# Four PSUM banks for gate and up, and a quotient whose squares stay in SBUF and whose factor and gate GpSimd applies

### What is the reference?

```python
# B = 4, T = 512, C = 512, inner width 1408
ek = exp(min(k, 30)); ekv = ek * v
n, d = scan(ekv), scan(ek)          # a = a*decay + x, forward (f) and reverse (b) in time
euk = exp(min(u + k, 30))
num = nf + nb - ekv + euk * v
den = df + db - ek + euk
base = sigmoid(r) * num / max(den, 1e-8) * (0.8 + 0.2 * tf)

x = x + rmsnorm((silu(base0 @ Wg) * (base0 @ Wu)) @ Wd)   # layer 0: base0 from r = x
x1 = x                                                    # layer 1: r = x1
xf = layernorm(base1) * gamma + beta
tile = argmax of sign(xf) . tile signatures, within the best cluster
out = x1 + spline of the 8 channels of that tile
```

### Which lines change?

Gate and up go round four banks (0, 1, 2 and the quotient's former bank 6). Both squares now stay in SBUF. GpSimd multiplies the gate into the numerator (first layer) and then the first square; VectorE is left with one operation per step. ScalarE adds 1 to the gate's tanh and makes the seed with an exponential of the denominator's bits. In the rows of y, x1 is VectorE's first instruction, and ScalarE takes its seed and exponentials after the tanh of x1. At the end, the ranges are turned between table look-ups.

```diff
-        FB, Y0, YB, TR0 = 3, 3, 2, 4
-        own_ps, work_ps = ps[:, 5, :], ps[:, 6, :]
+        FFN_BANKS = (0, 1, 2, 6)
+        FB, Y0, YB, TR0 = 3, 3, 2, 4
+        own_ps = ps[:, 5, :]
...
-            return ps[:, (2 * j + part) % FB, :]
+            return ps[:, FFN_BANKS[(2 * j + part) % len(FFN_BANKS)], :]
...
# GpSimd, seeded(k)
+                if l == 0:
+                    g.wait_ge(s["gate_raised"], based_at[(b, m)] + 1)
+                    g.tensor_tensor(G[:, i, 1, :], G[:, i, 1, :], xTb[:, m, :], ALU.mult).then_inc(s["numerator_gated"], 1)
...
+            def factored(k):
+                i = k % 2
+                g.wait_ge(s["numerator_seeded"], k + 1)
+                g.wait_ge(s["factor_squared"], 2 * k + 1)
+                g.tensor_tensor(G[:, i, 1, :], G[:, i, 1, :], F[:, i, 0, :], ALU.mult).then_inc(s["numerator_factored"], 1)
...
# GpSimd, a pair
+                    if mixing(b, j)[2] is not None:
+                        factored(mixing(b, j)[2])
                     g.wait_ge(s["hidden_high"], e + 1)
                     g.tensor_tensor(h_lo[:, j, :], Tg[:, j % 2, :], h_hi[:, j, :], ALU.subtract).then_inc(s["hidden_low"], 1)
...
# ScalarE
-                a.activation(F[:, i, 0, :].bitcast(i32), G[:, i, 0, :].bitcast(i32), ACT.Copy, scale=-1.0, bias=SEED)
+                a.activation(F[:, i, 0, :], G[:, i, 0, :].bitcast(i32), ACT.Exp, scale=SEED_SCALE, bias=SEED_BIAS)
...
-                for (sl, tt, _), dst in zip(factors, (work_ps, F[:, i, 0, :])):
+                for (scale, bias), dst in zip(SQUARES, (F[:, i, 0, :], EU[:, i, :])):
...
                 a.activation(xTb[:, m, :], xTb[:, m, :], ACT.Tanh, scale=0.5)
+                a.activation(xTb[:, m, :], xTb[:, m, :], ACT.Identity, bias=1.0).then_inc(s["gate_raised"], 1)
...
# TensorE
-                            for jj, part in ((0, 0), (0, 1), (1, 0)):
+                            for jj, part in ((0, 0), (0, 1), (1, 0), (1, 1)):
...
-                            if part == 1 and j >= 1:
-                                pe.wait_ge(s["silu_ready"], e)
-                            elif part == 0 and j >= 2:
-                                pe.wait_ge(s["hidden_ready"], e - 1)
+                            if j >= 2:
+                                pe.wait_ge(s[("silu_ready", "hidden_ready")[part]], e - 1)
...
-            look_up(range(4, 8))
+            look_up(range(4, 5))
             pe.wait_ge(s["ranges_updated"], B)
             for i in range(2):
                 nc.tensor.transpose(ps[0:TILES, 3, P * i:P * (i + 1)], run[:, i, :], ident[:, :]).then_inc(s["ranges_turned"], 1)
+            look_up(range(5, 6))
...
# VectorE, the quotient: first_factor, second_factor and gate_input become
+            def divide(k):
+                    v.wait_ge(s["numerator_factored"], k + 1)
+                    v.wait_ge(s["factor_squared"], 2 * k + 2)
+                    nc.vector.scalar_tensor_tensor(q1[:, m, :] if l else xTb[:, m, :], EU[:, i, :], REST_SQ,
+                                                   G[:, i, 1, :], ALU.add, ALU.mult).then_inc(s["quotient_ready"], 1)
...
# VectorE, a row block of y: the new order
                 if first:
+                    if ahead:
+                        ahead()
                     v.wait_ge(s["y_root"], t + 1)
                     nc.vector.scalar_tensor_tensor(z[:, t, :], y_bank(c), stat[:, RS, c:c + 1], z[:, t, :],
                                                    ALU.mult, ALU.add).then_inc(s["x1_ready"], 1)
+                    if start:
+                        start()
+                    add_own(w)
+                    floor_under(w)
+                    divide(r)
                     v.wait_ge(s["x1_tanh_ready"], t + 1)
                     nc.vector.scalar_tensor_tensor(xf[:, c, :], y_bank(c), 1.0, xf[:, c, :], ALU.add, ALU.mult,
                                                    accum_out=stat[:, SUM, c:c + 1]).then_inc(s["mixed_ready"], 1)
+                    if t < NCH - 1:
+                        shift()
```

More of the change, by code:

```diff
@@ L21 @@
 BIG = float(2.0 ** 126)
-SEED = float(0x7EF311C3)
 E30 = float(np.exp(np.float64(30.0)))
@@ L41 @@
 ROUND = float(2 ** 23)
[L42 to L55, removed]
+SEED_SCALE = -float(np.log(2.0)) / 2.0 ** 23
+SEED_BIAS = 127.0 * float(np.log(2.0)) - float(np.log(1.0307378))
+LEAD, ROOT, NEAR, REST_SQ = 0.32685756, 2.65032281, 0.88099305, 1.10915772
+SQUARES = ((float(np.sqrt(LEAD)), float(-np.sqrt(LEAD) * ROOT)), (1.0, -NEAR))
 def build_program(nc, xT, kT, x, cond, w0, w1, u0, u1, gu_pack, gu_scale, dn_pack, dn_scale,
@@ L84, in build_program @@
     based_at = {(b, m): i for i, (b, m) in enumerate((b, m) for b, m, l in steps if l == 0)}
-    factors = reciprocal_factors()
+    quotient_at = {(b, m): k for k, (b, m, l) in enumerate(steps) if l == 0}
     ctx = ExitStack()
@@ L426, in seeded @@
                 g.tensor_tensor(G[:, i, 1, :], G[:, i, 1, :], F[:, i, 1, :], ALU.add).then_inc(s["numerator_summed"], 1)
+                b, m, l = steps[k]
+                if l == 0:
+                    g.wait_ge(s["numerator_summed"], k + 1)
+                    g.wait_ge(s["gate_raised"], based_at[(b, m)] + 1)
+                    g.tensor_tensor(G[:, i, 1, :], G[:, i, 1, :], xTb[:, m, :], ALU.mult).then_inc(s["numerator_gated"], 1)
                 g.wait_ge(s["seed_ready"], k + 1)
                 g.tensor_tensor(EU[:, i, :], G[:, i, 0, :], F[:, i, 0, :], ALU.mult).then_inc(s["denominator_seeded"], 1)
-                g.wait_ge(s["numerator_summed"], k + 1)
+                if l == 0:
+                    g.wait_ge(s["numerator_gated"], based_at[(b, m)] + 1)
+                else:
+                    g.wait_ge(s["numerator_summed"], k + 1)
                 g.tensor_tensor(G[:, i, 1, :], G[:, i, 1, :], F[:, i, 0, :], ALU.mult).then_inc(s["numerator_seeded"], 1)
+            def factored(k):
[3 more added lines that the diff above has]
+                g.tensor_tensor(G[:, i, 1, :], G[:, i, 1, :], F[:, i, 0, :], ALU.mult).then_inc(s["numerator_factored"], 1)
             def split_base(b, ms):
@@ L469, in _ @@
             seeded(0)
+            factored(0)
             exponentials(2)
@@ L473, in _ @@
             slope_signs()
+            factored(1)
             split_base(0, (0,))
@@ L479, in _ @@
             low_part(PAIRS + 2, 1)
+            factored(2)
             split_base(0, (1,))
@@ L482, in _ @@
             split_base(0, (2,))
+            factored(3)
             low_product(1)
@@ L488, in _, with rows @@
             low_product(4)
-            def rows(t, first=True, second=True, cap=None, weigh=None):
+            def rows(t, first=True, second=True, cap=None, weigh=None, divide=None):
                 c, c1 = t % TC, (t - 1) % TC
@@ L498, in rows @@
                     g.tensor_tensor(stat[:, RS, c:c + 1], stat[:, SSQEPS, c:c + 1], half[:, :], ALU.pow).then_inc(s["y_root"], 1)
+                if divide is not None:
+                    factored(divide)
                 if cap is not None:
@@ L519, in mix, with mix_first @@
                 _, weigh, _, cap = mixing(b, i)
-                if cap is not None and i < PAIRS:
-                    exponentials(shares[cap])
                 if weigh is not None:
                     seeded(weigh)
+            def mix_first(b, i):
+                cap = mixing(b, i)[3]
+                if cap is not None:
+                    exponentials(shares[cap])
             def iteration(b, last):
+                mix_first(b, -1)
                 mix(b, -1)
@@ L534, in iteration @@
                         rows(TC * b, first=False)
+                    mix_first(b, j)
                     if b == 0:
@@ L539, in iteration @@
                 for c in range(TC):
-                    rows(TC * b + c, second=c > 0, cap=mixing(b, PAIRS + c)[3], weigh=mixing(b, PAIRS + c)[1])
+                    rows(TC * b + c, second=c > 0, cap=mixing(b, PAIRS + c)[3], weigh=mixing(b, PAIRS + c)[1],
+                         divide=mixing(b, PAIRS + c)[2])
             g.wait_ge(s["late_inputs_loaded"], 16 * 3)
@@ L607, in squares @@
                 a.wait_ge(s["numerator_seeded"], k + 1)
[L608 to L611, removed]
-                for (sl, tt, _), dst in zip(factors, (work_ps, F[:, i, 0, :])):
-                    a.activation(dst, EU[:, i, :], ACT.Square, scale=-sl, bias=sl + tt).then_inc(s["factor_squared"], 1)
+                for (scale, bias), dst in zip(SQUARES, (F[:, i, 0, :], EU[:, i, :])):
+                    a.activation(dst, EU[:, i, :], ACT.Square, scale=scale, bias=bias).then_inc(s["factor_squared"], 1)
             def tanh_x(b, m):
@@ L618, in tanh_x @@
                 a.activation(xTb[:, m, :], xTb[:, m, :], ACT.Tanh, scale=0.5).then_inc(s["gate_tanh_ready"], 1)
+                a.wait_ge(s["gate_tanh_ready"], based_at[(b, m)] + 1)
+                a.activation(xTb[:, m, :], xTb[:, m, :], ACT.Identity, bias=1.0).then_inc(s["gate_raised"], 1)
             def split_base(b, ms):
```

(67 more changed lines are left out.)

8 lines of the change are left out of this document (4 added, 4 removed).

### What does the profiler show before the change?

One profiled execution on the slowest core, in us unless ns is written; L12 is line 12 of the kernel. 1 busy time (PEld: TensorE's weight loads), 2 busy tenths in 40 slices (PEclk: granted clock), 3 DMA queues, 4 the chain that ended last, 5 costly groups with the idle time before them and its releaser, 6 DMA issues.

```text
span 601.3 us, 6121 instructions
## 1 busy us (share of the span) xinstructions
PE 407.9 (68%) x1866; PEld 185.2 (31%) x1878; DVE 494.4 (82%) x712; ACT 326.9 (54%) x628; POOL 359.3 (60%) x299
## 2 busy tenths in 40 slices
PE   0000156777866689869796997897879979996800
PEld 0000012233323234324352443343424424543500
DVE  3989847899998948999986789999867799486597
ACT  2643603555546877545666774465677544358405
POOL 2484674977765674765666567467474844536146
PEclk9999997898899899979887999797979989998555
DMA  7500020000024010001000210001000000220004
GB/s 253 194 18 17 1 70 17 19 17 18 19 86 159 19 70 19 27 11 35 19 35 1 70 37 17 19 17 37 18 1 11 26 0 1 101 80 0 1 1 107
DMA packets 14513, 25.06 MB, mean 42 GB/s; under 512 B 3152, under 2 KB 3344, under 8 KB 14480
## 3 DMA queue, kind: packets, MB, share of 16 engines
q1 hardware_dynamic: 13040, 24.62, 11.6%
q0 software_dynamic: 1440, 0.04, 0.7%
HBM read 20.42 MB, written 4.24 MB: 41 GB/s over the span
## 4 chain that ended last, share of the span: by engine, by line
DVE 44%; PE 19%; issue 18%; ACT 6%; POOL 5%; POOLq 0%; DVEq 0%; ACTq 0%
DVE F L1034 11%; DVE G L1041 7%; DVE F L1050 3%; PE ps L938 3%; PE ps L940 3%; PE ps L939 3%; DVE G L1066 3%; DVE ps L1058 3%; PE ps L835 2%; DVE Tg L1266 2%; DVE Tg L1270 2%; PE ps L836 2%; PE ps L837 2%; DVE xs L1215 2%; PE ps L885 2%
## 5 line engine op out<-in xcount | busy, mean ns | idle before, releaser
L835 PE MATMUL ps<-base_hi,wg_hi 128*128 128x512 f16 x352 | 140.8, 400 | 79.2 <-DVE Tg L1266 42.1
L836 PE MATMUL ps<-base_lo,wg_hi 128*128 128x512 f16 x352 | 140.1, 398 | 0.0
L837 PE MATMUL ps<-base_hi,wg_lo 128*128 128x512 f16 x352 | 139.7, 397 | 0.0
L532 POOL TENSOR_TENSOR h_lo<-Tg,h_hi 128x512 f16<-128x512 f32 x44 | 51.9, 1179 | 98.8 <-ACT h_hi L788 98.7
L938 PE MATMUL ps<-wd_hi,h_hi 128*128 128x512 f16 x176 | 70.8, 402 | 30.2 <-DVE xf L1190 17.3
L788 ACT ACTIVATE h_hi<-Tg 128x512 f16<-128x512 f32 x44 | 27.7, 629 | 108.5 <-DVE Tg L1270 108.5
L1041 DVE TENSOR_TENSOR_SCAN G<-ps,F 128x512 f32<-128x512 f32 x64 | 78.9, 1275 | 1.1
L835 PEld LDWEIGHTS ps<-base_hi,wg_hi 128*128 128x128 f16 x352 | 35.6, 101 | 134.1 <-DVE Tg L1266 53.7
L419 POOL TENSOR_TENSOR ekv<-E,vs 128x512 f32<-128x512 f32 x32 | 40.7, 1271 | 54.8 <-ACT E L582 34.3
L940 PE MATMUL ps<-wd_hi,h_lo 128*128 128x512 f16 x176 | 70.0, 398 | 0.6
L939 PE MATMUL ps<-wd_lo,h_hi 128*128 128x512 bf16 x164 | 66.0, 403 | 0.0
(11 more groups left out here) (169 smaller groups left out, 890.5 us busy)
## 6 DMA issues: line engine op xcount, KB each, us to landing
kbuf<-in_kT SPq DMA_DIRECT2D x32, 256.0 KB, 3.1
xTb<-in_xT SPq DMA_DIRECT2D x4, 1024.0 KB, 5.0
z<-in_x SPq DMA_DIRECT2D x4, 1024.0 KB, 10.7
out<-z SPq DMA_DIRECT2D x16, 256.0 KB, 2.7
h_lo<-in_gu_pack SPq DMA_DIRECT2D x1, 704.0 KB, 6.5
xf<-in_gu_scale SPq DMA_DIRECT2D x1, 704.0 KB, 7.8
z<-in_dn_pack SPq DMA_DIRECT2D x1, 640.0 KB, 11.7
h_hi<-in_dn_scale SPq DMA_DIRECT2D x1, 640.0 KB, 12.2
```

The lines of the kernel that those rows point to most:

```text
L532: g.tensor_tensor(h_lo[:, j, :], Tg[:, j % 2, :], h_hi[:, j, :], ALU.subtract).then_inc(s["hidden_low"], 1)
L835: nc.tensor.matmul(dst, wg_hi[:, m, cols], base_hi[:, m, :], start=(m == 0), stop=False)
L836: nc.tensor.matmul(dst, wg_hi[:, m, cols], base_lo[:, m, :], start=False, stop=False)
L837: return nc.tensor.matmul(dst, wg_lo[:, m, cols], base_hi[:, m, :], start=False, stop=(m == CT - 1))
```

### How fast was the old version?

| what | before |
|---|---|
| median of 3 runs | 602.71 us (602.38 to 603.23) |
| profiled execution | 603.06 us, span 601.3 us |
| TensorE matmuls | 407.9 us (68%) |
| VectorE | 494.4 us (82%) |
| ScalarE | 326.9 us (54%) |
| GpSimd | 359.3 us (60%) |
| chain that ended last | VectorE 44%, TensorE 19%, issue 18%, ScalarE 6%, GpSimd 5% |

### What was predicted before the run?

VectorE was taken to bound the middle batches under gate and up, a chain over all engines the rows of y. Gains of 15 + 6 + 2 + 2 = 25 us gave 578 us, range 566 to 592.

### Did it help?

Run time went up by 9.3%.

The changed kernel takes 659.36 us (median of 4, 656.14 to 660.41) against 602.55 us: a ratio of 1.0933 (95% interval 1.0893 to 1.0972), 56.8 us slower. The forecast was 578 us.

A forecast was written before the change was run, and what follows sets the result against it.

The forecast's parts named there:

- The step on x1: Rows of y: x1 first shortens the loop back to TensorE; 2 us net per batch, 6 in all.
- the wait for the root: Rows of y: about 5 GpSimd products, 6.5 us, come ahead of small powers VectorE already awaits (28.5 us, nine waits).
- The step on gate and up: Middle batches, under gate and up: VectorE's 84.15 us fall to 80; 5 us per batch, 15 us for three.
- GpSimd's new products: GpSimd's one queue: 32 + 16 products at about 1338 ns, some 64 us added.
- the 33.2 that VectorE was to save: Whole kernel: first factor (32 x 693 ns) and gate's product (16 x 686 ns) leave VectorE, 22.2 + 11.0 us.
- the fourth bank to shorten this wait: Gate and up: TensorE runs a whole pair ahead, so part of VectorE's 24.5 us of tanh waits should go.
- The step on the start: Start of the kernel: two more products per step on GpSimd's chain, taken as even.
- The step on the last batch: Last batch: gives some 2 us.
- Turning the ranges early: End of the kernel: earlier turning of the ranges saves some 2 of the 4.1 us wait.
- The strongest way to a slower kernel: GpSimd's queue becomes the chain, holding back low halves of h and roots of y; near 613 us; slower 0.06.

### Why was the prediction wrong?

Three stretches of a batch are named below: the pairs (from the first to the last product of silu), the rows (from the first x1, a row block of y scaled and added to x, to the last mix, the second layer's quotient gated by the tanh of x1) and the head (from there to the next batch's first product of silu).

**The main cause.** The kernel got 56.8 us slower, and the largest single part is the new order of the rows of y: x1 first on VectorE, with ScalarE's seed, exponentials and signs moved behind it. With only that order undone the changed kernel took 638.6 us instead of 659.4 (20.8 back); with only that order put into the kernel before, it took 621.0 us instead of 602.4 (18.6 more). The second part is the division, VectorE's one remaining operation of the quotient, both operands of which now lie in SBUF: one operand back in PSUM returned 15.0 us (629.0 to 614.1, banks and orders equal). The third is GpSimd's product of the first factor, queued behind the selection of the second layer's slices: 9.5 us alone, 6.4 with the rows' order undone first. The fourth bank cost 3.1. Undone one after another these give 20.8 + 6.4 + 3.1 + 15.0 = 45.3 of 56.8 us.

**The step on x1: first in its row, it shortens the loop back to TensorE, 2 us net per batch.** This is the step that failed worst. The rows went from 32.1 to 41.5 us in a middle batch. In the kernel before, the cap, own weight, sum and floor of a row's quotient stood ahead of x1 in VectorE's queue and ran while GpSimd was still busy with the last row. Behind x1 they start only when x1 has its root, and that root stands in GpSimd's queue behind the last quotient's products. So 4.8 us of VectorE from x1 to the floor, 1.9 us of ScalarE (seed, exponential, scaled value) and 9.8 us of GpSimd came to lie in one loop: 16.5 us from the second x1 to the third, against 10.9. The order is the larger part of that: put alone into the kernel before, it made this step 14.8 us, and undone alone in the changed kernel, it left 13.0. The prediction had seen the wait for the root (28.5 us in all; 57.3 after) and priced GpSimd's extra products into it, but it did not ask what VectorE had been doing ahead of x1, nor what then waits for that work.

**The head of the next batch, which the prediction did not have.** TensorE's queue holds the turning of signs ahead of the next batch's gate. In the changed kernel that turning waited 6.86 us for the late third row and its signs, and the granted clock of the 9 us from there on was 0.74, against 1.00 over the like 9 us before; its matmuls lasted 0.63 us there, 0.38 at full clock, so this stretch is partly at 1.2 GHz instead of 2.4. The head took 6.9 us against 2.3. With the order of the rows undone it stayed at 6.5: TensorE then stood idle for 4.38 us until the third row's mix, which came behind a division of 1.74 us. With four banks 43 matmuls instead of 34 run from the next batch's first one to its first product of silu. With both orders undone, three banks instead of four took 2.5 us off that head (7.6 to 5.1 in the second batch).

**The step on gate and up: VectorE's 84 us of 90 fall to 80, part of its waits for the gate's tanh go, 5 us per batch.** The row was misread first: of those 90 us (from 228 to 318) gate and up are multiplied only in the first 60, to 288.3; the rest is beside y. In the pairs VectorE was busy for 64.70 of 68.65 us, and of what the change took off it only four factors, 2.8 us, lay there; the four gate products lay beside y. Pairs got 5.1 us longer instead, for two reasons. In the fourth pair GpSimd's product of the factor stood behind the selection in GpSimd's queue; GpSimd idled 4.29 us for the choice, selected for 3.69, and VectorE's division waited 4.22. And the division was not the operation that the sum took it for: 1.03 us on average against 0.69, up to 2.60 us in the changed kernel, and up to 3.61 us beside the selection once it no longer waited for its factor. The sum also left out that VectorE's cap of the exponents would slow beside GpSimd's new products: 25.5 us instead of 15.2, and 16.8 with those products back on VectorE. With the division's 11.0 us more, these 10.3 us take back 21 of the 33.2 that VectorE was to save.

**Where the expected gain went.** With the orders, the banks and the PSUM operand all put back, and the products still on GpSimd, pairs took 68.13 us against 68.65 before: half a microsecond of the 5. The freed operation turned into a wait. VectorE's queue at a pair that carries a step of the quotient, first in the kernel before and then in the changed one:

```profile
276.53 0.75 DVE L1066 TENSOR_SCALAR G<-ps,floor 128x512 f32<-128x512 f32 x1
...
278.46 0.69 DVE L1266 SCALAR_TENSOR_TENSOR Tg<-Tg,ps 128x512 f32<-128x512 f32 x1 [0.59 <-ACT Tg L770]
```

```profile
301.23 0.74 DVE L1086 TENSOR_SCALAR G<-ps,floor 128x512 f32<-128x512 f32 x1
303.15 0.69 DVE L1266 SCALAR_TENSOR_TENSOR Tg<-Tg,ps 128x512 f32<-128x512 f32 x1 [1.18 <-ACT Tg L789]
```

ScalarE beside the latter:

```profile
302.00 0.63 ACT L621 ACTIVATE F<-G 128x512 f32<-128x512 int32 x1 [0.16 <-DVE G L1086]
302.54 0.58 ACT L789 ACTIVATE Tg<-ps 128x512 f32<-128x512 f32 x1
```

The gate's tanh stands behind the seed in ScalarE's queue, and the seed waits for VectorE's floor. From the floor to the next product of silu it is 1.93 us before and 1.92 after. Before, VectorE did its second factor in that gap and waited 0.59 us; now it waits 1.18. The prediction expected the fourth bank to shorten this wait, but the row named only ScalarE as the releaser, and the fourth bank cost 3.1 us on balance: with three banks the heads got 7.3 us shorter in all and the last batch 4.4 longer. The waits for that tanh within the pairs were 13.5 us in all before and 21.4 after.

**The step on the start: it comes out even.** The first product of silu came 6.7 us later (91.87 against 85.13). GpSimd's queue has two more products per step there, and the low halves of the first input stand behind them. That this is the reason is not shown: with those products back on VectorE the first product still came 4.9 us later (90.02), and no run isolates this part.

**The step on the last batch: some 2 us faster.** Up to its first x1 it got 4.4 us slower (72.7 against 68.3).

**What was right.** Turning the ranges early cut the wait at the end from 4.1 to 1.0 us. GpSimd's new products were priced at some 64 us, and it was busy for 67.3 us more. The strongest way to a slower kernel, GpSimd's queue as the chain, was named but given 6 in 100, and priced at 613 us because it took the loss to be a share of the added work. Most of what was lost, 45.3 of 56.8 us, came back with that work left on GpSimd: it was order, contention and the fourth bank.

**What stays open.** 11.5 us are left (614.1 against 602.5) when the orders, the fourth bank and the operand in SBUF are undone: 5.4 at the start and 3.5 to 3.9 in each of three heads, less some 5 gained elsewhere, mostly in the first batch's pairs and at the end. Much of the heads is TensorE's clock. From the next batch's first matmul to its first product of silu, the kernel before and then the kernel of 614.1 us, behind the second batch:

```profile
334.60:341.90 7.30, 7.30 (x34) 3.33 (x35) 3.29 (x6) 5.62 (x14) 3.68 (x5) 1.00 0.47 144
```

```profile
341.47:351.62 10.15, 10.15 (x34) 3.98 (x35) 2.14 (x5) 5.31 (x14) 4.03 (x5) 0.71 0.30 103
```

The same 34 matmuls took 2.9 us more at a granted clock of 0.71 instead of 1.00 (third figure from the end); 14 of them lasted 0.5 to 0.63 us, partly at 1.2 GHz, instead of 0.38. TensorE had stood idle for 2.1 us just before it turned the signs, against 0.4. GpSimd's 48 products are the likely cause of what is left, but no run shows it: the one that put them back on VectorE gave VectorE two more operations with both operands in SBUF (1.09 to 1.39 us each) and took 632.8 us, so it weighs contention, not the queue.

### What carries over to other kernels?

An instruction moved to the front of a queue pushes back what stood there: before moving it, ask what that work released and whether the moved instruction's own input waits for it in the end. Work taken off the busiest engine is worth only what the next wait leaves of it, and a wait for an engine can be a wait for what stands ahead in that engine's queue. Check what a window holds before naming it after one stage. Price a VectorE operation by where its operands lie: one operand kept in PSUM was worth 15.0 us here, with GpSimd busy beside it.

### What was unexpected of the hardware?

A VectorE operation of 128x512 with both operands in SBUF took from 0.68 to 3.61 us according to what GpSimd was doing, and with one operand in PSUM 0.68 (at most 0.69) beside the same GpSimd operation. It goes the other way too: GpSimd's low half of h lasted 1.16 us as a rule and 1.54 in the changed kernel when it met such a division. VectorE's cap, with one operand in SBUF and its output there, took 0.42 us with GpSimd idle and up to 1.55 us beside its operations; on average it rose from 476 to 798 ns in the changed kernel. The Trainium skill's "SBUF — State Buffer", section "Who interferes with whom", counts such an operation among those that can contend, in a mode that uses both ports. No run here shows that mode.
